# Attention numerators as the stationary operand: a reordered attention loop with smaller portions of side work

**Profile.** How to read it: one execution, slowest core, us unless ns; L and a number is a source line. 1 busy time by engine, 2 the same in 40 slices (tenths; PEclk the granted TensorE clock), 3 DMA queues, 4 the chain that set the end, 5 groups by cost and what they waited for, 6 DMA issues and landing times.

```text
span 1691.1 us, 30877 instructions; the slowest of 8 cores (1654.1 to 1691.1 us)
## 1 busy us (share of the span) xinstructions
PE 1351.3 (80%) x9715; PEld 556.8 (33%) x9715; DVE 1015.2 (60%) x1965; ACT 1229.5 (73%) x1348; POOL 137.7 (8%) x162
## 2 busy tenths in 40 slices
PE   0787777965678778887888888999999999758996
PEld 0343322321234323332233333433343334223332
DVE  2678488636554467667675566638656684652445
ACT  1667676865657777887788887878788888759871
POOL 3111000030011100000000200101001000010000
PEclk9999998978789899999999999999999999879999
DMA  9433521143789311214111641435344521214556
GB/s 196 144 100 107 64 43 33 26 110 69 134 157 153 65 18 30 45 35 85 35 32 48 113 81 39 61 63 76 60 70 60 85 54 42 89 62 158 166 187 229
DMA packets 193546, 144.78 MB, mean 86 GB/s; under 512 B 139887, under 2 KB 165487, under 8 KB 191954
## 3 DMA queue, kind: packets, MB, share of 16 engines
q0 software_dynamic: 76640, 51.01, 20.4%
q1 hardware_dynamic: 101152, 82.72, 16.9%
q10 hardware_dynamic: 15600, 9.08, 2.0%
HBM read 136.76 MB, written 46.79 MB: 109 GB/s over the span
## 4 chain that ended last, share of the span: by engine, by line
PE 44%; DVE 23%; issue 12%; ACT 10%; DMA 6%; another core or an unknown queue 2%; SPq 1%; ACTq 1%; DVEq 1%
PE PS L783 9%; PE PB L805 7%; PE PA L805 7%; ACT pt L1542 7%; PE PG L682 3%; PE PG L667 3%; PE PG L476 2%; PE PG L448 2%; DVE r_q L831 2%; DMA mt_scr<-FA 2%; PE PS L728 2%; PE PG L427 2%; DVE r_s L833 2%; DVE FA L1176 1%
## 5 line engine op out<-in xcount | busy, mean ns | idle before, releaser
L1542 ACT ACTIVATE pt<-PS 128x1024 bf16<-128x1024 f32 x1024 | 1017.8, 1025 | 312.0 <-PE PS L783 263.7
L805 PE MATMUL PA<-pt,vt 64*128 64x512 bf16 x2048 | 552.1, 392 | 61.9 <-DVE osb L882 55.6
L805 PE MATMUL PB<-pt,vt 64*128 64x512 bf16 x2048 | 552.9, 392 | 6.9 <-remote 6.7
L783 PE MATMUL PS<-qt,kt 64*128 64x512 bf16 x2048 | 413.6, 394 | 94.8 <-ACT pt L1542 91.1
L805 PEld LDWEIGHTS PA<-pt,vt 64*128 64x128 bf16 x2048 | 193.5, 97 | 160.2 <-issue 80.6
L783 PEld LDWEIGHTS PS<-qt,kt 64*128 64x128 bf16 x2048 | 110.6, 95 | 349.9 <-issue 292.2
L805 PEld LDWEIGHTS PB<-pt,vt 64*128 64x128 bf16 x2048 | 192.3, 97 | 97.3 <-issue 22.3
L831 DVE CAST r_q<-PG 128x512 bf16<-128x512 f32 x112 | 76.9, 686 | 115.0 <-PE PG L427 64.3
L427 PE MATMUL PG<-ckv,wk 128*128 128x512 bf16 x256 | 75.8, 398 | 12.7 <-DVE FA L1158 5.0
L706 PE MATMUL PS<-idbf,FA 128*128 128x128 bf16 x256 | 22.3, 238 | 74.1 <-ACT FA L1506 74.0
L448 PE MATMUL PG<-wv,ckv 128*128 128x128 bf16 x1024 | 74.8, 222 | 7.7 <-DVE vt L858 6.0
(11 more groups left out here) (241 smaller groups left out, 1603.3 us busy)
## 6 DMA issues: line engine op xcount, KB each, us to landing
FA<-x SPq DMA_DIRECT2D x32, 512.0 KB, 3.7
bx<-x SPq DMA_DIRECT2D x32, 256.0 KB, 2.8
sg_scr<-osb SPq DMA_DIRECT2D x32, 256.0 KB, 2.1
a_scr<-bx SPq DMA_DIRECT2D x32, 256.0 KB, 2.5
mt_scr<-FA SPq DMA_DIRECT2D x32, 256.0 KB
FA<-fw POOLq DMA_DIRECT2D x32, 256.0 KB, 4.8
FA<-fw POOLq DMA_DIRECT2D x8, 1024.0 KB, 9.4
FA<-sg_scr SPq DMA_DIRECT2D x16, 512.0 KB, 4.8
```

The lines of the kernel that those rows point to most:

```text
L783: m = e.matmul(sb_[:, h * 512:(h + 1) * 512], kt[64 * h:64 * h + 64, p % 2, kc * 128:(kc + 1) * 128], qt[64 * h:64 * h + 64, p % 2, qb * 5 ...
L805: m = e.matmul(PB if h else PA, vt[r, p % 2, k, 64 * h:64 * h + 128], pt[r, k % RING, h * 512:(h + 1) * 512], start=(k + cross == 0), stop ...
L1542: e.activation(pt[:, i % RING, :], s_bank(i), AF.Exp, scale=0.125).then_inc(sem["a_ex"], 1)
```

**Old kernel.**

- median time: 1691.78 us (1687.94 to 1700.2, 3 runs)
- profiled execution: 1692.66 us, span 1691.1 us
- spans of the cores: 1654.1 to 1691.1 us
- busy, share of the span: PE 80%, PEld 33%, DVE 60%, ACT 73%, POOL 8%
- chain that ended last: PE 44%, DVE 23%, issue 12%, ACT 10%, DMA 6%
- normalisation of the pass-through rows on ScalarE (L1552): 32 activations of 805 ns

**Computes.**

```python
xn = layernorm(x)
# s: multi-head latent attention with rope, 16 heads of 64, all keys
h = layernorm(xn); c_q = h @ w_down_q.T; c_kv = h @ w_down_kv.T
q, k, v = c_q @ w_up_q.T, c_kv @ w_up_k.T, c_kv @ w_up_v.T
attn = softmax(rope(q) @ rope(k).T / 8)
s = (attn @ v) @ w_out.T + xn
# g: 511 tokens chosen by a router pass a transformer block, the others pass through
sel = top_k(xn @ router_w, 512)[:511]
x1 = xn[sel] + masked_attention(rmsnorm(xn[sel])) @ wo
x2 = x1 + gelu(rmsnorm(x1) @ w1) @ w2
g = silu(scatter(x2 * w[sel]) or xn)
return s * g
```

**Change tried.** The exponentials become the stationary operand: a step has eight products, each with 128 rows, 128 query columns loaded and 65 columns moving (64 of the value and one of ones), so the result has queries as rows and its denominator in column 64. The division is done in that layout straight from PSUM, and a transpose on TensorE (`tr`) brings it back as side work. Scores are issued two steps ahead, value products one step behind the exponential, and at most two matmuls of 512 columns of side work belong to a step, where up to three did. In the feed-forward block's attention the value products turn likewise. The ring of `pt` has 6 entries for 8, the pass-through work is spread by a fixed pace, its normalisation goes to VectorE, and two stores move to SyncE's queue.

```diff
-RING = 8
-QUADS = NKC // 4
-PROJ_PACE = 5
+RING = 6
+PROJ_PACE = 6
+PROJ_AHEAD = 3
+VW = 66
...
+def base_at(i, shift):
+    j, r = divmod(i - BASE_FIRST - shift, BASE_PACE)
+    return j if r == 0 and 0 <= j < BASES else None
...
-    def may(self):
-        return self.turns * PROJ_PACE <= self.now % (NQB * NKC)
-    def fill(self):
-        if self.spare:
-            self.spare -= 1
-            return
-        yield from self.units()
-        p, n = self.pair + 1, 0
-        if p in self.open and self.may():
-            self.turns += 1
-            for end in self.left[p]:
-                n += 1
-                yield
-                if end:
-                    break
-            else:
-                self.open.discard(p)
-        if n:
-            self.spare = n - 1
-        else:
+    def may(self, ahead=0):
+        return self.pair + 1 in self.open and self.turns * PROJ_PACE <= self.now % (NQB * NKC) + ahead
+    def proj_turn(self):
+        p = self.pair + 1
+        self.turns += 1
+        for end in self.left[p]:
             yield
-    def units(self):
-        while self.due:
-            u = self.due.pop(0)
-            if u == NU - NQB:
-                for _ in self.ffn:
-                    yield
-                self.ffn_open = False
-            if u >= NU - NQB:
-                yield from self.outp(u - (NU - NQB))
-            self.done = u
+            if end:
+                return
+        self.open.discard(p)
     def run(self):
         for _ in self.head:
             yield
         while True:
-            yield from self.units()
-            ran = False
-            for end in self.ffn:
-                ran = True
-                if end is None:
-                    yield from self.fill()
-                    continue
-                yield
-                if end:
-                    break
-            else:
-                self.ffn_open = False
-            for _ in range(1):
-                yield from self.units()
-                p = self.pair + 1
-                if p in self.open and self.may():
-                    self.turns += 1
-                    for end in self.left[p]:
-                        ran = True
+            if self.due:
+                u = self.due.pop(0)
+                yield from self.tr(u)
+                self.shown = u
+                continue
+            if self.may():
+                yield from self.proj_turn()
+                continue
+            if self.ffn_open:
+                end = next(self.ffn, "end")
+                if end == "end":
+                    self.ffn_open = False
+                elif end is None:
+                    if self.spare:
+                        self.spare -= 1
+                    elif self.may(PROJ_PACE * PROJ_AHEAD):
+                        n = 0
+                        for _ in self.proj_turn():
+                            n += 1
+                            yield
+                        self.spare = max(n - 1, 0)
+                    else:
                         yield
-                        if end:
-                            break
-                    else:
-                        self.open.discard(p)
-            if not ran:
-                yield
+                else:
+                    yield
+                    while not end:
+                        end = next(self.ffn)
+                        yield
+                continue
+            if self.out is None and self.made < NQB and self.shown >= NU - NQB + self.made:
+                self.out = self.outp(self.made)
+            if self.out is not None:
+                for end in self.out:
+                    yield
+                    if end:
+                        break
+                else:
+                    self.out = None
+                    self.made += 1
+                continue
+            yield
...
+        def tr(u):
+            b = bank(("tr", u))
+            e.wait_ge(sem["v_fl"], 2 * u + 2)
+            for c in range(4):
+                m = e.transpose(b.bitcast(BF16)[:, c * 128:(c + 1) * 128], oq[:, u % 2, c, :], idbf)
+            m.then_inc(*t.up(sem["p_turn"]))
+            yield
...
-        side.step(0)
-        for q in range(NS // 4):
-            i = 4 * q
-            tensor_scores(e, i + 1)
-            if q:
-                tensor_av(e, q - 1, 0)
-            tensor_scores(e, i + 2)
-            side.step(i + 1)
-            side.step(i + 2)
-            tensor_scores(e, i + 3)
-            if q:
-                tensor_av(e, q - 1, 1)
-            if i + 4 < NS:
-                tensor_scores(e, i + 4)
-                side.step(i + 3)
-                side.step(i + 4)
-        side.step(NS - 1)
-        tensor_av(e, NS // 4 - 1, 0)
-        tensor_av(e, NS // 4 - 1, 1)
+        tensor_scores(e, 1)
+        for i in range(NS):
+            if i % NKC != 1 and i:
+                tensor_values(e, i - 1)
+            if i + 2 < NS:
+                tensor_scores(e, i + 2)
+            side.step(i)
+            if i % NKC == 1:
+                tensor_values(e, i - 1)
+        tensor_values(e, NS - 1)
...
-    def tensor_av(e, q, cross):
-        u, kc = divmod(4 * q, NKC)
+    def tensor_values(e, i):
+        u, kc = divmod(i, NKC)
         p, qb = unit(u)
-        if cross:
-            e.wait_ge(sem["p_al"], q + 1)
-        else:
-            e.wait_ge(sem["a_ex"], 4 * q + 4)
-            if q:
-                e.wait_ge(sem["p_av"], q)
+        e.wait_ge(sem["a_ex"], i + 1)
+        if kc % 4 == 0 and qb == 0:
+            e.wait_ge(sem["v_turn"], TURN[("v", p, kc // 4)])
+        for h in range(2):
             if kc == 0 and u > 0:
-                e.wait_ge(sem["v_fl"], u)
-            if qb == 0:
-                e.wait_ge(sem["v_turn"], TURN[("v", p, kc // 4)])
-        for k in range(kc, kc + 4):
-            for low in range(2):
-                h = low ^ cross
-                r = slice(64 * low, 64 * low + 64)
-                m = e.matmul(PB if h else PA, vt[r, p % 2, k, 64 * h:64 * h + 128], pt[r, k % RING, h * 512:(h + 1) * 512],
-                             start=(k + cross == 0), stop=(k == NKC - 1 and cross == 1), skip_group_check=True)
-        m.then_inc(sem["p_av" if cross else "p_al"], 1)
+                e.wait_ge(sem["v_fl"], 2 * (u - 1) + h + 1)
+            for c in range(4):
+                m = e.matmul((PA, PB)[h][:, c * 128:c * 128 + 65], pt[:, i % RING, h * 512 + c * 128:h * 512 + (c + 1) * 128],
+                             vt[:, p % 2, kc, h * VW:h * VW + 65], start=(kc + c == 0), stop=(kc == NKC - 1 and c == 3), skip_group_check=True)
+        m.then_inc(sem["p_av"], 1)
...
-        def copies(u):
-            e.wait_ge(sem["p_av"], QUADS * (u + 1))
-            if u >= 1:
-                e.wait_ge(sem["v_ot"], u)
-            if u < 28:
-                e.wait_ge(sem["dBS"], 32 * (u + 1 if u < 24 else 26 + 2 * (u - 24)))
-            e.tensor_copy(osa, PA).then_inc(*c.up(sem["v_own"]))
-            e.tensor_copy(osb, PB).then_inc(sem["v_fl"], 1)
-        def quotient(u, k):
+        def quotient(u):
+            e.wait_ge(sem["p_av"], NKC * (u + 1))
+            if u >= 2:
+                e.wait_ge(sem["p_turn"], TURN[("tr", u - 2)])
+            for h in range(2):
+                e.reciprocal(dinv[:, u % 2, 4 * h:4 * h + 4], o_view(h)[:, :, 64]).then_inc(*c.up(sem["v_own"]))
+            for h in range(2):
+                if h == 0:
+                    own()
+                e.tensor_tensor(oq[:, u % 2, :, 64 * h:64 * h + 64], o_view(h)[:, :, 0:64],
+                                dinv[:, u % 2, 4 * h:4 * h + 4].unsqueeze(2).broadcast_to([128, 4, 64]), ALU.mult).then_inc(sem["v_fl"], 1)
+        def tr(u):
+            b = turn()
+            if u >= 4:
+                e.wait_ge(sem[f"dO{u % 4}"], 16 * (u // 4))
+            e.tensor_copy(ots[:, u % 4, :], b.bitcast(BF16)[:, 0:512]).then_inc(*t.up(sem["v_turn"]))
+            yield
+        def base(j, k):
             if k == 0:
-                e.wait_ge(sem["v_fl"], u + 1)
-                e.transpose(den[64:128, :], osa[64:128, :]).then_inc(*c.up(sem["v_own"]))
-                e.transpose(den[0:64, :], osb[0:64, :]).then_inc(*c.up(sem["v_own"]))
+                e.wait_ge(sem["dBX"], 16 * (j + 1))
+                e.wait_ge(sem["v_nh"], 1)
+                if j:
+                    e.wait_ge(sem["v_b"], j)
+                e.tensor_scalar(bd, bx, r1h[:, j // 2:j // 2 + 1], nmh[:, j // 2:j // 2 + 1], ALU.mult, ALU.add).then_inc(sem["v_bs"], 1)
             elif k == 1:
-                own()
-                e.reciprocal(dinv[64:128, :], den[64:128, 0:512:32]).then_inc(*c.up(sem["v_own"]))
-                e.reciprocal(dinv[0:64, :], den[0:64, 0:512:32]).then_inc(*c.up(sem["v_own"]))
-                own()
-                e.tensor_copy(dswp[0:64, :], dinv[64:128, :]).then_inc(*c.up(sem["v_own"]))
-                e.tensor_copy(dswp[64:128, :], dinv[0:64, :]).then_inc(*c.up(sem["v_own"]))
```

(179 more changed lines are left out.)

278 lines of the change are left out of this document (89 added, 189 removed).

**Forecast.** The prediction took the kernel as bound by TensorE and ScalarE taking turns over 1024 attention steps: 1692 us less 155 (half of 312 us idle) and 20 (normalisation) is about 1515 us, between 1435 and 1600 us.

**Effect.** New time over old: 0.9604, so faster.

The changed kernel takes 1627.82 us (median of 10 runs, 1615.25 to 1693.97) beside 1689.58 us before (10 runs): a ratio of 0.9604, 95% interval 0.9564 to 0.9643, some 62 us or 4.0% faster. The forecast was 1515 us. In the execution of 1693.97 us the cores of one die had a granted clock of about 0.81 where the others had 0.93, and the ratio leaves such executions out. The profiled execution took 1625.92 us, its span is 1624.3 us.

The account below looks back on a forecast made before the run.

Parts of the forecast that it names:

- TensorE's total hardly changes, and the gain is the pacing: Attention steps: TensorE at 1.1 to 1.2 us a step, evenly cut, close to ScalarE's; about 155 us gained.
- The price of a product: Value products of an attention step: eight at most about 0.57 us, expected 0.40 to 0.45 us; before, 0.54 us.
- The branch in which the loads aren't hidden: Value products: each costs its load's 97 ns, eight 0.78 us, kernel near 1720 us; slower by over 1%: 0.04.
- half of the 312 us of idle time: Idle time ahead of ScalarE's exponentials in the attention steps: about 155 us of it was to go.
- the drains go: Units' ends: the value products' waits for the two drains, 55.6 us in all, were to disappear.
- The sum: Whole kernel: 1692 us less 155 us of idle time and 20 us of normalisation, about 1515 us.
- The waits of the gathers and masks stay: Gathers and masks: their waits were to remain, as were the stages before and behind the steps; no size given.
- some 20 us were forecast: ScalarE: the normalisation that leaves it was to save some 20 us.

**Why the direction was right and the time was not.**

**The main cause: the cheaper value products, not the order.** Two runs show it from both sides. The kernel before, with nothing changed but that each value product streams half of its columns (the other half of the queries is left out), took 1631.8 us (ratio 0.9642, 0.9572 to 0.9712), the same as the full change's 1627.8 us (0.9604, 0.9564 to 0.9643). The changed kernel with every product issued twice took 1762.5 us, 4% slower than before, with TensorE at 67% of the chain of work that ended last. The forecast had it the other way round: "TensorE's total hardly changes, and the gain is the pacing". That the direction came out right is in part luck: the doubled products, 16 at 0.029 us or about 0.46 us a step, are close to the price that the forecast took, and at that price the new order was slower than the old.

**The price of a product was mis-sized.** Eight products of 65 columns with a 128-column load each were put at 0.40 to 0.45 us a step, by the value projection with its 128 columns, 11 in 0.78 us. That row was divided by 11 with the modelled end of the last, some 0.23 us, still in it: its products start 0.055 us apart, so eight of 128 columns are 0.44 us already. The eight of 65 columns take about 0.23 us: in the trace they start 0.029 us apart. The load's own row, 0.10 us, is hidden. Before, a step's products took 0.43 us up to the next scores. The branch in which the loads aren't hidden and the kernel gets slower did not happen. The Trainium skill, TensorE: Matmul & The Clock Gate, section Back-to-back issue gap, gives the isolated gap of a matmul at the full clock as N / 2.4 + 2.5 ns for N columns, which makes an estimate of 29.6 ns for 65; the trace agrees at 29 ns. Its 81 ns for a stream of 128-column products with loads is not what this trace shows, where eight of the value projection in 0.62 us, the last 0.234 of it, start 0.055 us apart.

**The pacing was judged too kindly.** The size of the portions of side work does count: with up to three matmuls a portion instead of two, the changed kernel cost 47 us more (1674.7 us, ratio 0.9894, 0.9802 to 0.9985). But the old order at the cheap price had portions of three too, and took 1631.8 us. So with the cheap price and portions of three in both, the new order is about 43 us slower than the old one, and the smaller portions pay that back: as a whole the new order brings nothing over the old, 1627.8 against 1631.8 us. Small portions in the old order were not tried, and the change's other parts (the shorter ring of `pt`, the pace of the pass-through work, the moved stores) were not tried singly. One cost of the new order that the forecast left out can be read from the timelines, though no run isolates it. The scores use 64 rows, the products and the side matmuls now 128, and at each change of that form the next matmul starts about 0.1 us later. Between 940 and 1400 us, side matmuls start 0.319 us after the last score where 0.21 is the length of its stream, and scores 0.125 us after the last product, whose neighbours stand 0.029 apart. Before, products and scores had the same 64 rows and followed each other without a gap (0.212 and 0.223 us, one stream), and scores met 128-row work twice in four steps; now they do in every step. That is some 0.20 us a step instead of 0.10, which takes back about half of the 0.20 us that the products save.

**The gain came only where TensorE sets the pace.** The forecast took half of the 312 us of idle time ahead of the exponentials, over all steps alike. It fell by 88 us, to 224.4. From the end of the feed-forward attention on, the steps went from 1.35 us each (647 us for 480) to 1.18 (680 us for 576). Ahead of that there is no gain, 691 us for 447 steps where before it was 789 us for 543, with the 96 missing steps still to be made: there steps wait for VectorE and for DMA. VectorE takes its work in order, and while it stands at a DMA the division of a unit stands behind it, and the products behind that. So "the drains go" failed as well: the products waited 55.6 us for the copies at the units' ends and wait 53.1 us for divisions, 31.9 us of it in one wait behind the load of the token positions.

**Other waits of ScalarE were put at nothing.** The sum counts idle time ahead of the exponentials alone and says "The waits of the gathers and masks stay". ScalarE's idle time ahead of three other groups (the exponentials of the feed-forward attention, the tanh of the block's gelu, the table load for the sines of the token positions), first before the change, then after it:

```profile
L1436 ACT ACTIVATE FA<-FA 128x1024 bf16<-128x1024 f32 x32 | 33.9, 1060 | 0.0
L1468 ACT ACTIVATE FA<-FA 128x512 f32<-128x512 f32 x32 | 20.1, 627 | 4.3 <-DVE FA L1240 4.0
L1419 ACT ACT_TABLE_LOAD x2 | 2.6, 1283 | 18.1 <-DVE FA L1109 18.1
```

```profile
L1427 ACT ACTIVATE FA<-FA 128x1024 bf16<-128x1024 f32 x32 | 33.7, 1054 | 14.0 <-DVE FA L1137 12.9 <-PE PG L617 1.1
L1464 ACT ACTIVATE FA<-FA 128x512 f32<-128x512 f32 x32 | 20.2, 630 | 24.9 <-DVE FA L1232 24.9
L1411 ACT ACT_TABLE_LOAD x2 | 2.6, 1283 | 34.2 <-DVE FA L1089 34.2
```

It went from 22.4 to 73.1 us, nearly all of it ended by VectorE. So of the 88 us won ahead of the exponentials and the 23 us of work that left ScalarE, 51 us went here, which makes 60 of the 67 us between the two profiled spans. Whether VectorE comes later for them or ScalarE sooner no run parts.

**Taking those early waits away is not the missing gain.** In the changed kernel with 20 empty portions more ahead of the load of the token positions, the wait of 31.9 us fell to 1.7 us, and the kernel took 1629.4 us all the same. With 48 steps more in the stretch in which the mask makes its rounds through DRAM it took 1646.1 us, and with the feed-forward score portions split it took 1623.2 us (0.960). Each made the steps of its own stretch cheaper and the time came back in a later one, at more low clock of TensorE or with the output projection pressed against the end; which of the two costs how much no run isolates. What a schedule that avoids both would win was not tried and stays open.

**The clock gives part back.** In the feed-forward attention TensorE waits for VectorE, and its clock falls to 1.2 GHz for some microseconds. Here the changed kernel, first as a timeline, then by window (stretch, length, busy us and instructions of PE, PEld, DVE, ACT and POOL, granted clock, DMA share, GB/s):

```profile
655.32 0.37 PE L597 MATMUL PG<-FA 64*128 64x512 bf16 x1 [2.78 <-DVE r_q L821]
...
658.73 1.04 PE L608 MATMUL PG<-fv,FA 128*128 128x65 bf16 x16 [2.37 <-DVE FA L1137]
...
659.58 0.41 PE L798 MATMUL PA<-vt,pt 128*128 128x65 bf16 x4
...
660.14 0.61 PE L783 MATMUL PS<-qt,kt 64*128 64x512 bf16 x2
...
663.19 0.29 PE L798 MATMUL PA<-vt,pt 128*128 128x65 bf16 x4
```

```profile
650.00:656.00 6.00, 3.06 (x37) 1.61 (x36) 5.45 (x12) 3.27 (x4) 1.75 (x2) 1.00 0.92 87
656.00:662.80 6.80, 4.43 (x58) 3.09 (x56) 3.93 (x10) 3.10 (x3) 0.00 (x0) 0.52 0.22 80
662.80:668.00 5.20, 4.40 (x50) 2.32 (x49) 2.96 (x7) 4.94 (x6) 0.00 (x0) 0.97 0.14 50
```

TensorE was busy 3.06 of 6 us and waited 2.78 us at a stretch; then the clock is 0.52, four products take 0.41 us for 0.28, two scores 0.61 for 0.39. In the feed-forward attention of the changed kernel a step that lies wholly in the low clock takes about 2.1 us in the mean, one in the full clock 1.26; waits are in both, so the difference is not the clock's alone. The low clock lasts 231 us of the whole (median of the cores) where it lasted 180 before, 300 us in the old order with half of the columns, and 183 us with the products twice: in these runs less work on TensorE goes with more time at the low clock. The cut counts too, as portions of three in the new order, at the same work, had 290 us. The Trainium skill, TensorE: Matmul & The Clock Gate, section What's actually happening, says that the throttled state is the default and that activity releases it; the three windows agree, at 1.00, 0.52 and 0.97.

**What held.** ScalarE's own work fell as forecast: its 32 normalisations of 805 ns went, and its busy time went from 1229.5 to 1206.1 us, where some 20 us were forecast.

**What to carry to other kernels.**

Put a price on a short matmul from its start-to-start distance, not from the row of its load or from a busy total, and count the changes between 64-row and 128-row forms that a new order makes. Where two engines take turns, split the steps by what paces them before an idle total is shared out: saved work is worth its time only in the steps in which that engine sets the pace, and there an even spread of the side work counts too (47 us here). Count the waits of that engine's other instructions as well, as they can take back what is won (51 us here). A wait that is taken away early is a gain only if the steps it frees are not lost again in a later stretch or at the end.

**What was not expected of the hardware.**

A product of 65 columns with its own 128-column load costs 0.029 us in a row of them, though the load's row is 0.10 us. Going from 64-row scores to 128-row work, or back, goes with about 0.1 us more from start to start each time (0.319 for 0.223 us, 0.125 for 0.029 us). Halving the value products' columns in the old order brought more low clock (300 us, 180 before) and still 3.6% less time.
